# Group-wise forward DFT inside the convolution products, spilled gated modes, and the inverse DFT inside the last convolution

### Which function is being tuned?

```python
def _block_causal_attention(x, qw, kw, vw, ow, k):   # T = nc * k = 256 tokens
    ...
def _causal_conv(x, dw, pw):
    ...
    y = jax.lax.conv_general_dilated(xp, dw, window_strides=(1,), padding='VALID', dimension_numbers=('NCH', 'OIH', 'NCH'), feature_group_count=D)
    y = jax.nn.gelu(y, approximate=False)
    y = jnp.einsum('ncl,oc->nol', y, pw)
    return y.transpose(0, 2, 1).reshape(B, nc, L, D)
def _forward(...):
    chunks = x.reshape(B, nc, C, D)                  # C = 64 tokens, D = 1024
    Xh = jnp.fft.rfft(chunks.astype(jnp.float32), axis=2)   # 33 modes
    X_low, X_high = (Xh[:, :, :k, :], Xh[:, :, k:, :])      # k = 4
    A_r = _block_causal_attention(X_low.real, q_w, k_w, v_w, o_w, k)
    A_i = _block_causal_attention(X_low.imag, q_w, k_w, v_w, o_w, k)
    H_r = _causal_conv(X_high.real, dw_r, pw_r)
    H_i = _causal_conv(X_high.imag, dw_i, pw_i)
    g = jax.nn.sigmoid(chunks.mean(axis=2) @ gate_w.T)[:, :, None, :]
    A_high = jax.lax.complex(H_r * g, H_i * g) + X_high
    A_low_fused = alpha * A_low + (1.0 - alpha) * X_low
    Y = jnp.fft.irfft(jnp.concatenate([A_low_fused, A_high], axis=2), n=C, axis=2)
def lowprec_linear(x, w, b, m_bits, bk):             # blocks of 32, 3 mantissa bits
    return jnp.einsum('bsk,nk->bsn', block_quant(x), block_quant(w)) + b
...
xn = _layernorm(x)                                   # x: (8, 4096, 1024)
s = _L0_attn_ref(xn, ...)
g = _silu(lowprec_linear(gelu(lowprec_linear(xn, w_fc, b_fc)), w_proj, b_proj))   # 4096 hidden
x = x + s * g
```

### Which lines change?

Only group 0 is loaded, normalised and transformed ahead. The tiles of groups 1 to 3 are normalised and transformed in the quarters of groups 0 to 2, two tiles in each quarter, beside one weight unit. The convolution and the pointwise products of groups 0 to 2 now come before attention, each with a gate product of its own. Their gated modes (12 pairs of tiles) are stored to DRAM by GpSimd. Then follow Q, K, V, attention and the output projection. The last convolution (group 3) contains the inverse DFT of the first 24 tiles, on spilled modes read back through a four-deep buffer, with s in a ring of three instead of two and its stores issued by ScalarE. The weight units are reordered: 15 in groups 0 to 2, two before the attention and 8 parts (instead of 16) in it, 28 parts after the attention, and 9 parts in the last quarters. The diagonal matrices are built at the start, on VectorE, GpSimd and ScalarE. The sigmoids are now made of tanh. The selection matrix holds 16 chunks and a constant row.

Runs of more than three removed lines are left out; the kernel before has them.

```diff
+NT_EARLY = 24
+def n_early(z):
+    return min(NT_EARLY, max(0, 2 * (z - 2)))
...
+    hg_s = nc.dram_tensor("hg_s", [12, 116, 2048], BF16, kind="Internal").ap()
...
     def dft_slot(n):
-        ps = psA if n % 4 < 2 else psB
-        return ps.ap()[:, 1024 * (n % 2):1024 * (n % 2) + 1024]
+        lo = 0 if n < 8 and n % 2 == 1 else 1024
+        return psB.ap()[:, lo:lo + 1024]
+    def y_slot(n):
+        if n < NT_EARLY and n % 3 == 2:
+            return psA.ap()[:, 1024:2048]
+        if n < NT_EARLY and n % 3 == 1:
+            return psB.ap()[:, 0:1024]
+        return psB.ap()[:, 1024:2048]
+    def third(t, k):
+        return t.ap()[:, 1024 * (k % 3):1024 * (k % 3) + 1024]
...
+        for n in range(4, 12):
+            load_xt(e, n)
         load_wu(e, 0)
         load_wu(e, 1)
-        for n in range(POS_FC[15]):
+        for g in range(3):
+            if g >= 1:
+                store_wu(e, 5 * g - 1)
+            load_wu(e, 5 * g + 2)
+            for q in range(4):
+                load_xt(e, 8 * g + 2 * q + 12)
+                load_xt(e, 8 * g + 2 * q + 13)
+                store_wu(e, 5 * g + q)
+                load_wu(e, 5 * g + 3 + q)
+        store_wu(e, 14)
+        for n in range(15, 22):
             load_wu(e, n + 2)
             store_wu(e, n)
-        load_wu(e, POS_FC[15] + 2)
-        store_wu(e, POS_FC[15])
+        for k in range(12):
+            if k >= 4:
+                e.wait_ge(t_y, 2 * k - 6)
+            else:
+                e.wait_ge(t_op, 4)
+                e.wait_ge(hg_st[0], 16 * 6)
+                e.wait_ge(hg_st[1], 16 * 6)
+            e.dma_start(out=Hr.ap()[0:116, 2048 * (k % 4):2048 * (k % 4) + 2048],
+                        in_=hg_s[k]).then_inc(hr_ld[k % 4], 16)
+            if k >= 4 and k % 2 == 0 or k == 3:
+                load_wu(e, 24 if k == 3 else 23 + k // 2)
+                store_wu(e, 22 if k == 3 else 21 + k // 2)
+        for n in (27, 28):
+            load_wu(e, n + 2)
+            store_wu(e, n)
...
+    def pool_hg(e, k):
+        e.wait_ge(v_h, 2 * k + 2)
+        e.dma_start(out=hg_s[k], in_=Hg.ap()[0:116, 2048 * (k % 2):2048 * (k % 2) + 2048]) \
+            .then_inc(hg_st[k % 2], 16)
     def gpsimd_program(e):
         e.wait_ge(x_ld[3], 16)
...
+        load_w(e, pwr.ap(), pwrT_h, D, pwr_ld)
+        load_w(e, gow.ap(), gwT_h, D, gw_ld)
+        load_w(e, pwi.ap(), pwiT_h, D, pwi_ld)
         e.wait_ge(v_cst, 1)
...
+        for n in range(8):
+            pool_rstd(e, n)
+        e.wait_ge(cst_ld, 16 * NCST)
+        for dblk in range(4):
+            for j in range(KS):
+                c = dblk + 8 * (j + KS)
+                last = e.tensor_scalar(dwdg_ap(1, j, dblk), I128b.ap(),
+                                       dw_t.ap()[:, c:c + 1], None, op0=AluOpType.mult)
+            last.then_inc(p_dw, 1)
+        for g in range(3):
+            pool_rstd(e, 8 * g + 8)
+            pool_rstd(e, 8 * g + 9)
+            for q in range(4):
+                if q < 3:
+                    pool_rstd(e, 8 * g + 2 * q + 10)
+                    pool_rstd(e, 8 * g + 2 * q + 11)
+                pool_hg(e, 4 * g + q)
+                if g == 1 and q == 0:
+                    load_w(e, kvw.ap()[:, 0:2048], kwT_h, 256, kv_ld)
+                    load_w(e, kvw.ap()[:, 2048:4096], vwT_h, 256, kv_ld)
+                if g == 2 and q == 0:
+                    e.wait_ge(t_conv, 48)
+                    load_w(e, qwA.ap(), qwT_h[0:896, :], D, qw_ld)
+                    load_w(e, qw7.ap(), qwT_h[896:1024, :], D, qw_ld)
...
-        if n >= 1:
+        if k < 12:
+            src = Hr.ap()[0:116, 2048 * (k % 4):2048 * (k % 4) + 2048]
+            e.wait_ge(hr_ld[k % 4], 16 * (k // 4 + 1))
+            if n >= 3:
+                e.wait_ge(s_s2, n - 2)
+        else:
+            src = Hg.ap()[0:116, 2048 * (k % 2):2048 * (k % 2) + 2048]
+            e.wait_ge(v_h, 2 * k + 2)
             e.wait_ge(s_s2, n)
         base = 64 * ((n // 4) % 2)
         mt = n // 8
         for hf in range(2):
...
+            bk = y_slot(n)[:, 512 * hf:512 * hf + 512]
+            e.matmul(bk, Wr.ap()[0:116, 128 * a:128 * a + 128],
+                     src[:, 512 * hf:512 * hf + 512], start=True, stop=False)
             e.matmul(bk, Wi.ap()[0:116, 128 * a:128 * a + 128],
-                     Hg.ap()[0:116, h0 + D:h0 + D + 512], start=False, stop=False)
+                     src[:, D + 512 * hf:D + 512 * hf + 512], start=False, stop=False)
...
     def tensor_program(e):
         e.wait_ge(fp_ld, 16)
-        for n in range(NSUB):
+        for n in range(8):
             pe_dft(e, n)
         e.wait_ge(cst_ld, 16 * NCST)
+        for g in range(3):
+            for z in range(16):
+                pe_conv(e, g, z)
+                if z == 9:
+                    pe_gate(e, g)
+            for q in range(4):
+                k = 4 * g + q
+                pe_gbc(e, k)
+                pe_pw(e, k, 0)
+                if q == 0:
+                    e.wait_ge(s_conv, 16 * g + 16)
+                    pe_wtr(e, 5 * g)
+                pe_dft(e, 8 * g + 8 + 2 * q)
+                pe_pw(e, k, 1)
+                pe_dft(e, 8 * g + 9 + 2 * q)
+                pe_wtr(e, 5 * g + 1 + q)
         pe_qkv(e)
-        pe_gate(e)
+        pe_gate(e, 3)
+        e.wait_ge(v_v, 2)
+        pe_wtr(e, 15)
         pe_scores(e, 0)
         for b in range(8):
             pe_ptr(e, b)
             if b + 1 < 8:
                 pe_scores(e, b + 1)
+            if b == 0:
+                e.wait_ge(s_wev, 16)
             pe_pv(e, b)
             pe_otr(e, b)
         pe_oproj(e)
...
+        for z in range(16):
+            pe_conv(e, 3, z)
+            for n in range(n_early(z - 1), n_early(z)):
+                pe_irfft(e, n)
+        for q in range(4):
+            k = 12 + q
+            pe_gbc(e, k)
+            if q == 0:
+                e.wait_ge(s_s2, NT_EARLY)
+            pe_pw(e, k, 0)
+            if q >= 1:
+                e.wait_ge(s_gbc, k + 1)
+                pe_irfft(e, 2 * k - 2)
+            if k == 15:
+                pe_xtr(e, 0)
+            pe_pw(e, k, 1)
+            if q >= 1:
+                pe_irfft(e, 2 * k - 1)
         e.wait_ge(s_gbc, 16)
         pe_irfft(e, NSUB - 2)
         pe_irfft(e, NSUB - 1)
         pe_xtr(e, 1)
         pe_ffn(e)
...
+    def dve_gm(e, g):
+        e.wait_ge(s_ev, 8 * g + 8)
+        if g >= 1:
+            e.wait_ge(t_gate, g)
+        x0 = XlTb.ap().rearrange("p (k c t m) -> p k c t m", k=8, c=2, m=4)[
+            :, :, 0, 16 * g:16 * g + 16, 0]
+        gm = GmT.ap().rearrange("p (k t) -> p k t", k=8)
+        e.tensor_copy(gm[:, :, 0:16], x0)
+        e.tensor_copy(gm[:, :, 32:48], x0).then_inc(v_gm, 1)
+    def dve_ghl(e, g):
+        e.wait_ge(s_gate, g + 1)
+        e.tensor_tensor(Ghl.ap()[32:48, :], g32.ap()[32:48, :], Ghl.ap()[32:48, :],
                         op=AluOpType.subtract).then_inc(v_ghl, 1)
...
-        if k >= 2:
+        if k >= 14:
             e.wait_ge(t_y, 2 * k - 2)
+        elif k >= 2:
+            e.wait_ge(hg_st[k % 2], 16 * (k // 2))
         h0 = 2 * D * (k % 2) + D * comp
...
+    def dve_dw(e, dblk):
+        for j in range(KS):
+            c = dblk + 8 * j
+            last = e.tensor_scalar(dwdg_ap(0, j, dblk), I128b.ap(), dw_t.ap()[:, c:c + 1],
+                                   None, op0=AluOpType.mult)
+        last.then_inc(v_dw, 1)
     def vector_program(e):
         e.memset(cst.ap()[:, 1:2], -0.5).then_inc(v_cst, 1)
         e.memset(XlTb.ap().rearrange("p (k c t m) -> p k c t m", k=8, c=2, m=4)
                  [:, :, 1, :, 0:1], 0.0)
-        for n in range(NSUB):
+        e.memset(Hbi.ap().rearrange("p (c l) -> p c l", l=LR)[:, :, LI:LR], 0.0) \
+            .then_inc(v_hz, 1)
+        e.memset(GmT.ap(), 0.0)
+        e.memset(Ghl.ap()[64:65, :], 1.0)
+        for n in range(8):
             dve_ln(e, n)
...
+            if n == 2:
+                e.wait_ge(cst_ld, 16 * NCST)
+            if n >= 2:
+                dve_dw(e, n - 2)
+            dve_nmr(e, n)
+        dve_dw(e, 6)
+        dve_dw(e, 7)
+        for g in range(3):
+            dve_gm(e, g)
+            dve_ln(e, 8 * g + 8)
+            dve_ln(e, 8 * g + 9)
+            dve_w(e, 15 * g)
+            dve_nmr(e, 8 * g + 8)
+            dve_nmr(e, 8 * g + 9)
+            dve_w(e, 15 * g + 1)
+            dve_w(e, 15 * g + 2)
+            dve_ghl(e, g)
+            for q in range(4):
+                k = 4 * g + q
+                n = 8 * g + 2 * q + 10
+                u = 5 * g + 1 + q
+                dve_w(e, 3 * u)
+                dve_w(e, 3 * u + 1)
+                dve_gate_h(e, k, 0)
+                if q < 3:
+                    dve_ln(e, n)
+                    dve_ln(e, n + 1)
+                dve_w(e, 3 * u + 2)
+                if q < 3:
+                    dve_nmr(e, n)
+                    dve_nmr(e, n + 1)
+                dve_gate_h(e, k, 1)
+        dve_gm(e, 3)
```

(195 more changed lines are left out.)

225 lines of the change are left out of this document (68 added, 157 removed).

### What does the profiler show before the change?

The page is one execution under the profiler, slowest core; times in us unless marked ns, Lnnn a source line. Parts: engine busy times, 40 slices in busy tenths (PEclk is TensorE's granted clock), DMA queues, the critical chain, the costliest instruction groups (busy, mean ns, idle before and its releaser), DMA issues.

```text
span 1545.3 us, 24585 instructions; the slowest of 8 cores (1535.4 to 1545.3 us)
## 1 busy us (share of the span) xinstructions
PE 1325.1 (86%) x8672; PEld 842.7 (55%) x8672; DVE 1048.2 (68%) x1360; ACT 693.6 (45%) x1345; POOL 44.1 (3%) x79
## 2 busy tenths in 40 slices
PE   1238566999999947899999999999999999999964
PEld 1224333545454516756756766765765775775621
DVE  3466778986868423677677677677777778768653
ACT  3583437344344215635635634634643653653400
POOL 1110000000000000000000000000000000000000
PEclk9999557999999968899999999999999999999977
DMA  9969623564646658102113123113112202211211
GB/s 195 211 211 213 148 83 122 177 230 157 222 168 218 209 172 279 36 28 97 55 69 110 42 69 110 55 55 110 72 49 99 96 33 92 96 55 56 83 69 68
DMA packets 50168, 182.34 MB, mean 118 GB/s; under 512 B 5400, under 2 KB 7808, under 8 KB 45952
## 3 DMA queue, kind: packets, MB, share of 16 engines
q1 hardware_dynamic: 36048, 144.08, 27.8%
q0 software_dynamic: 14000, 36.70, 9.5%
HBM read 141.96 MB, written 50.33 MB: 124 GB/s over the span
## 4 chain that ended last, share of the span: by engine, by line
PE 74%; DMA 8%; DVE 5%; ACT 5%; DVEq 3%; issue 2%; SPq 1%; POOL 0%; ACTq 0%; POOLq 0%
PE psB L792 27%; PE psA L774 27%; PE psA L636 5%; DMA xt<-x 4%; PE psB L660 3%; PE psA L660 3%; DMA xa_t<-x 3%; PE psA L501 1%; PE psB L679 1%; DVEq L851 1%; PE psA L758 1%; PE psB L675 1%; DMA out<-s_t 1%; ACT xnb_t L1156 1%; PE psB L560 1%
## 5 line engine op out<-in xcount | busy, mean ns | idle before, releaser
L792 PE MATMUL psB<-WpjT,hq_t 128*128 128x512 bf16 x2048 | 452.0, 381 | 14.2 <-DVE th_t L934 14.2
L774 PE MATMUL psA<-xqT_t,WfcT 128*128 128x256 bf16 x4096 | 456.7, 275 | 8.3 <-ACT xqT_t L1240 5.1
L774 PEld LDWEIGHTS psA<-xqT_t,WfcT 128*128 128x128 bf16 x4096 | 403.8, 99 | 61.9 <-issue 9.0
L792 PEld LDWEIGHTS psB<-WpjT,hq_t 128*128 128x128 bf16 x2048 | 199.8, 98 | 248.5 <-issue 18.5
L1250 ACT ACTIVATE h_t<-psA,bfc_t 128x256 f32<-128x256 f32 x512 | 214.8, 473 | 178.7 <-PE psA L774 172.9
L894 DVE TENSOR_TENSOR acc_t<-acc_t,ab_t 128x512 bf16<-128x512 bf16 x224 | 95.2, 425 | 137.2 <-ACT ab_t L1261 119.9
L916 DVE TENSOR_TENSOR hq_t<-h_t,rsb_t 128x2048 int16<-128x2048 f32 x64 | 146.4, 2288 | 48.9 <-PE psB L792 46.8
L1261 ACT ACTIVATE ab_t<-h_t 128x512 bf16<-128x512 f32 x256 | 160.7, 634 | 5.4 <-DVE acc_t L894 5.4
L1266 ACT ACTIVATE xa_t<-xa_t,nmr_t,rstd_t 128x1024 f32<-128x1024 f32 x32 | 39.6, 1239 | 171.3 <-DMA xa_t<-x 171.3
L848 DVE TENSOR_REDUCE wam<-wst 128x64 f32<-128x2048 f32 x32 | 94.4, 2951 | 0.5 <-issue 0.5
L920 DVE TENSOR_TENSOR hq_t<-hq_t,scb_t 128x2048 bf16<-128x2048 int16 x64 | 78.4, 1225 | 6.2 <-issue 0.4
(11 more groups left out here) (136 smaller groups left out, 1312.7 us busy)
## 6 DMA issues: line engine op xcount, KB each, us to landing
xt<-x SPq DMA_DIRECT2D x32, 512.0 KB, 5.2
wst<-wpjP SPq DMA_DIRECT2D x16, 1024.0 KB, 7.6
wst<-wfcP SPq DMA_DIRECT2D x16, 1024.0 KB, 7.2
s_s<-s_ring POOLq DMA_DIRECT2D x32, 512.0 KB, 4.2
xa_t<-x SPq DMA_DIRECT2D x32, 512.0 KB, 4.0
s_t<-s_s SPq DMA_DIRECT2D x32, 512.0 KB, 3.3
x_t<-x SPq DMA_DIRECT2D x32, 512.0 KB, 4.4
out<-s_t SPq DMA_DIRECT2D x32, 512.0 KB, 2.9
```

The source lines that it names most:

```text
L774: last = e.matmul(psA.ap()[:, 512 * (q % 4) + TT * r: 512 * (q % 4) + TT * r + TT], WfcT.ap()[:, 1024 * t + 128 * s:1024 * t + 128 * s + 128],
L792: last = e.matmul(bankB(2 * a + nh), hq_t.ap()[:, TT * t + 128 * a:TT * t + 128 * a + 128], wp4[:, 8 * nh:8 * nh + 8, t, :], start=(t == 0 ...
```

### What were the times without the change?

| quantity | value |
|---|---|
| time, median of 3 runs | 1544.67 us (1543.77 to 1545.35) |
| time of the profiled execution | 1546.99 us, span 1545.3 us on its slowest core |
| spans of the 8 cores | 1535.4 to 1545.3 us |
| busy over the span: PE, VectorE (DVE), ScalarE (ACT), GpSimd (POOL) | 86%, 68%, 45%, 3% |
| forward DFT of all tiles, from the start to the first Q product | 0 to 123.4 us, PE busy 0.40 to 7.86 us in each 20 us up to 120 us |
| Q, K, V and gate products, then attention | 123.4 to about 154 us, then to 241 us |
| output projection, to the first convolution matmul | 241 to 264.6 us |
| four groups of convolution and pointwise products | from 264.6 us; the last pointwise products begin at 506.6 us |
| feed-forward products | a run of 48 first-layer matmuls at 585.4 us, then to the end |
| VectorE per tile of layer norm, 0 to 120 us | two statistics of 694 and 676 ns, and three small ones of 209, 159 and 153 ns |
| granted clock from 160 to 240 us | 0.50 of full speed |

### What was predicted before the run?

No single engine was taken to bound the old front; VectorE was to bound the new groups. 50 + 249 + 10 = 309 us, attention to 446, last convolution 75 to near 521, 15 later: 1545 + 15 = 1560 us, range 1530 to 1588.

### Faster or slower?

New time over old: 1.0308, so slower.

The changed kernel takes 1592.31 us (median of 4 runs, 1591.33 to 1592.76), against 1544.22 us for the kernel before beside it. The ratio is 1.0308, with a 95% interval of 1.0292 to 1.0325: 48 us slower, where 15 us had been forecast. All times in this document are of executions in which no die's cores ran slower than the other's; in some executions they do, and those are left out.

What follows compares the result with a forecast made beforehand.

Steps and rivals of the forecast that it cites:

- The start: First stage ahead of the groups: three quarters of its 123 us of transforms removed, group 0 begins at about 50 us.
- A group at 83 us, bound by VectorE, against 71.4 us before: Groups 0 to 2: VectorE needs about 15 us per quarter, more than TensorE; with 27 us convolution and gate, 83 us.
- The 10 us added for late weights of the gate and the pointwise products: Group 0: 10 us extra for late gate and pointwise weights, giving 50 + 249 + 10 = 309 us.
- Q to output projection 137 us: Attention part: took 141 us, should take 137 as its chain stays, ending at 446 us.
- the strongest way to a faster result: Groups at 75 us and TensorE's clock staying high in attention: 24 and 15 us off, near 1521 us; faster 0.27.
- The last convolution at 75 us: Last convolution with 24 inverse DFTs: taken as 75 us, last pointwise products near 521 us, 15 us later than before.
- 55 us of TensorE: Last convolution: 24 us, plus 31 us for 24 times six products, makes 55 us on TensorE.
- near 100 us of transfers: Last convolution: 12.6 MB of s, 5.7 MB of modes, about 14 MB of weight units, if all falls there.
- The tail to the feed-forward stays: After the last convolution: the tail to the feed-forward stays and what follows is untouched.
- The sum: Whole kernel: last pointwise products 15 us later than before, so 1545 + 15 = 1560 us.
- The forecast end of the output projection, 446 us: End of the output projection: 309 us ahead of Q, then 137 us, makes 446 us.

Runs made afterwards that it cites:

- the four that ran together: Changed kernel with mode loads in GpSimd's queue, 1583.97 us; early inverse DFTs left out, 1547.1; s stores cut, 1583.38; weight units 22 to 30 cut, 1594.17.

### Why was the prediction wrong?

**The main cause.** The change put 24 inverse DFTs, with 12 loads of spilled modes and 24 stores of s, into the last convolution, and that stage grew from 23.6 to 118.4 us. It did so in two parts. About 26 us are due to the shape of the mode loads: each was one DMA over 116 partitions in SyncE's queue, on which only four of the 16 DMA engines worked (a DMA share of 0.25 to 0.26 where nothing else ran), and whatever followed in the same queue landed late, 1 MB weight units after 25.4 us and even 256 KB ones after 22.9 us. With each load split into 112 and 4 partitions, and nothing else changed, the stage took 92.6 us, the DMA share in it rose from 0.70 to 0.94, and the kernel took 1567.9 us instead of 1592.3. The other part, up to about 69 us, is traffic and work of the stage itself: some 28 MB at 303 GB/s. With 7 MB less of weight loads on top of the split loads it took 80.1 us, and the 256 KB loads landed after 6.8 us. The two parts are not independent: with the mode loads left in one piece, 11 MB less of stores of s brought the stage to 94.6 us, and 7 MB less of weight loads to 102.5 us. With the early inverse DFTs and their transfers left out of the changed kernel, the stage took 22.7 us and the kernel 1547.1 us. That is still no faster than the kernel before (1.0023 times its time beside it), because the weight units on VectorE then held back the feed-forward: the stretch from the last convolution product to the first feed-forward product grew to 114.3 us, from 77.0 us before.

The Trainium skill, "DMA: Bandwidth & Descriptors", section "Why a DMA increments its semaphore by 16 and not by 1", says that a DMA is spread over the largest number of engines up to 16 that divides the slowest dimension of both sides. For 116 partitions that is 4, and for 112 it is 16. This case's traces agree for SyncE's queue: four packets at a time and a share of 0.26 where only loads over 116 partitions ran, and a share of 0.94 over the whole stage, instead of 0.70, once they were split. In GpSimd's queue the same load over 116 partitions did not stay on four engines: it took 83% of the 16.

Point by point:

- *The start.* It was forecast that group 0 would begin at about 50 us. Right: the first convolution product came at 48.6 us.
- *A group at 83 us, bound by VectorE, against 71.4 us before.* Right: 82.3 us, with VectorE's layer norm and weight steps in the chain between the products. The 10 us added for late weights of the gate and the pointwise products did not come, so the Q products began at 296.8 us and not at 309.
- *Q to output projection 137 us.* Right: 135.7 us. The granted clock in attention was 0.50 again, so the strongest way to a faster result, a clock that stays high there, did not come about.
- *The last convolution at 75 us.* This is the step that failed: it took 118.4 us. The forecast had both bounds beside each other, 55 us of TensorE and near 100 us of transfers at the 318 GB/s that the kernel before reached, and took a value between them, as if the transfers would hide or spread. They did not. TensorE's 55 us were low too: it was busy for 87.2 us at a granted clock of 0.72, and for 67.3 us at 0.94 in the run with split loads and less weight traffic. With the mode loads split the stage took 92.6 us at a share of 0.94, so the bound by bytes was the one to take. How many engines a mode load would use was not looked at, and it added 26 us. The diff shows the place: 116 partitions in one DMA on SyncE's queue, ahead of and behind weight units.
- *The tail to the feed-forward stays.* Right within 4 us: 81.1 us from the last convolution product to the first feed-forward product, against 77.0 us. But the last weight unit's load is now issued behind 8 MB of feed-forward weights and lands 32.5 us after its issue, in the chain. What it would give to issue it earlier was not tried.
- *The sum.* The gain ahead of the last convolution was real, 47.1 us, larger than the 35 us or so that the forecast implied. The loss in it was 94.8 us. The forecast end of the output projection, 446 us, came at 432.4 us, so 14 us of gain hid a part of the 43 us by which the last convolution was forecast too short.

### What carries over to other kernels?

Where a change gathers work from several stages into one, add up the bytes of every queue in that one stage and divide by the rate that a full share showed. If that is above the engines' own sum, take it as the length, not a middle value. Then look at the partition count of each new DMA and the queue that it is in: here 116 partitions in SyncE's queue ran on four engines and delayed everything behind them, and the same bytes as 112 and 4 partitions did not. The sign is a DMA share that sits at a quarter while short transfers land in over 20 us. Moving work forward only pays what the last stage before the next phase does not take back; ask also which engine holds that next phase back once the stage is short, here VectorE.

### What was not expected of the hardware?

- Loads over 116 partitions in SyncE's queue kept the DMA share at 0.25 to 0.26 (102 to 104 GB/s) where nothing else ran. That is 26 GB/s for each of four engines. With the loads split into 112 and 4 the same 2 us, with other transfers among them, ran at a share of 0.99 (412 GB/s), which is also 26 GB/s for each of 16.
- Behind such loads on SyncE's queue, a transfer of 256 KB took 22.9 us to land, and 6.8 us behind the split ones, while 512 KB stores issued by ScalarE in the same stage as the 22.9 us took about 7 us. The delay belonged to the queue.
- Moved to GpSimd's queue, the loads over 116 partitions let the units land in 10.7 us, but there one such load filled 83% of the 16 engines, against 26% in SyncE's queue. So the number of engines depended on the queue as well as on the partitions. The Trainium skill, "DMA: Bandwidth & Descriptors", section "Issuing engines are not separate DMA queues", says that DMAs issued by ScalarE, SyncE or GpSimd run on the same 16 DMA engines and interleave. The traces do not contradict that: the stage became 23 us shorter with a second queue that also spread the loads over more engines, and no run moved a load to another queue at an unchanged spread.
- The granted clock from 50 to 296 us was 0.90 in three kernels and 0.82 or 0.83 in the four that ran together, with 4 to 10 us more ahead of Q. Those four ran on one chip. From 220 to 250 us the granted clock was 0.81 in the run with the mode loads on GpSimd's queue and 1.00 in the changed kernel. The cause is open.
